# Eight loads of the hidden activations in flight between two projections, and residual tiles at other times

**Profile.** How to read it: one execution, slowest core, us unless ns; L and a number is a source line. 1 busy time by engine, 2 the same in 40 slices (tenths; PEclk the granted TensorE clock), 3 DMA queues, 4 the chain that set the end, 5 groups by cost and what they waited for, 6 DMA issues and landing times.

```text
span 3042.4 us, 32605 instructions; the slowest of 8 cores (3025.8 to 3042.4 us)
## 1 busy us (share of the span) xinstructions
PE 2830.0 (93%) x12583; PEld 1294.5 (43%) x12748; DVE 1470.9 (48%) x1178; ACT 1263.8 (42%) x1126; POOL 72.5 (2%) x20
## 2 busy tenths in 40 slices
PE   6787599999999999999999998999869989989998
PEld 2343344444444444444444443444424434434443
DVE  4455422222344444444587777887554433433311
ACT  3666456666344444544344444454233312222101
POOL 0222200000000000000000000000000000000000
PEclk7777599999999999999999999999989999999999
DMA  7999689999677877777689887997699898887754
GB/s 241 319 315 318 216 290 327 324 338 317 224 243 249 276 234 264 247 241 247 223 294 287 295 294 262 317 294 247 191 288 285 265 286 245 253 267 244 242 187 152
DMA packets 238664, 809.85 MB, mean 266 GB/s; under 512 B 14128, under 2 KB 129136, under 8 KB 166128
## 3 DMA queue, kind: packets, MB, share of 16 engines
q1 hardware_dynamic: 203696, 740.65, 74.8%
q10 hardware_dynamic: 34816, 67.12, 7.4%
HBM read 648.33 MB, written 159.38 MB: 265 GB/s over the span
## 4 chain that ended last, share of the span: by engine, by line
PE 64%; DMA 21%; DVE 6%; issue 3%; DVEq 2%; ACT 1%; SPq 1%; POOL 1%; ACTq 0%; POOLq 0%
PE pA L674 20%; PE pB L674 19%; PE pA L710 11%; PE pB L710 11%; DMA wst<-gw 4%; DMA park<-sg_scr 3%; DMA hb<-vw 2%; DMA sg_scr<-sg 2%; DMA os<-ow 2%; DMA sg_scr<-park 2%; DMA wst<-h_scr 2%; DMA os<-vw 2%; DMA os<-oq_scr 2%; PE pB L567 1%; DMA out<-zb 1%
## 5 line engine op out<-in xcount | busy, mean ns | idle before, releaser
L674 PE MATMUL pB<-X,wq 128*128 128x512 bf16 x4012 | 895.1, 381 | 13.1 <-DVE sg L923 7.9
L674 PE MATMUL pA<-X,wq 128*128 128x512 bf16 x4015 | 892.4, 380 | 15.3 <-DVE wq L857 5.3
L674 PEld LDWEIGHTS pB<-X,wq 128*128 128x128 bf16 x4096 | 401.7, 98 | 495.8 <-issue 16.5
L674 PEld LDWEIGHTS pA<-X,wq 128*128 128x128 bf16 x4096 | 400.8, 98 | 496.8 <-issue 16.1
L1200 ACT ACTIVATE hq<-wst 128x512 f16<-128x512 int32 x256 | 145.8, 621 | 415.3 <-DVE wst L1014 411.3
L710 PE MATMUL pB<-os,hq 128*128 128x512 fp8e4 x1216 | 274.9, 387 | 30.4 <-ACT hq L1200 21.0
L710 PE MATMUL pA<-os,hq 128*128 128x512 fp8e4 x1184 | 267.9, 387 | 19.5 <-ACT hq L1200 11.8
L1239 ACT ACTIVATE habs<-hb 128x2048 f32<-128x2048 f32 x63 | 120.2, 1909 | 390.6 <-DVE hmax L898 216.5
L1163 ACT ACTIVATE wst<-wst,cols 128x2048 int32<-128x2048 f32 x128 | 254.0, 1987 | 19.5 <-DVEq L838 17.7
L1176 ACT ACTIVATE os<-os,cols 128x2048 int32<-128x2048 f32 x64 | 128.0, 2002 | 266.1 <-DMA os<-ow 266.1
L1014 DVE TENSOR_TENSOR wst<-wst,park 128x1024 int32<-128x1024 f32 x128 | 153.4, 1222 | 171.4 <-DMA wst<-h_scr 169.7
(11 more groups left out here) (138 smaller groups left out, 1788.2 us busy)
## 6 DMA issues: line engine op xcount, KB each, us to landing
os<-ow SPq DMA_DIRECT2D x128, 1024.0 KB, 10.8
wst<-gw SPq DMA_DIRECT2D x124, 1024.0 KB, 12.6
os<-oq_scr SPq DMA_DIRECT2D x75, 1024.0 KB, 8.3
wst<-vw SPq DMA_DIRECT2D x64, 1024.0 KB, 9.4
h_scr<-hb SPq DMA_DIRECT2D x64, 1024.0 KB, 11.6
wst<-h_scr ACTq DMA_DIRECT2D x128, 512.0 KB, 7.4
owb<-oq_scr SPq DMA_DIRECT2D x37, 1024.0 KB, 7.8
os<-vw SPq DMA_DIRECT2D x32, 1024.0 KB, 16.5
```

The costliest lines, as they stand in the source:

```text
L674: mm = e.matmul(ps[:, n * 512:(n + 1) * 512], wq[j % NWQ][:, k, :], X[:, k, n * 512:(n + 1) * 512], start=(k == 0), stop=(k == NK - 1))
```

**Old kernel.**

- median of 3 runs: 3044.78 us (3040.39 to 3044.99)
- profiled execution, its own time: 3043.95 us
- its span on the slowest core (core 2): 3042.4 us
- spans of the 8 cores: 3025.8 to 3042.4 us
- mean granted TensorE clock: 0.949 to 0.953 of full speed
- busy share: PE, DVE, ACT: 93%, 48%, 42%
- HBM traffic of a core: 648.33 MB read, 159.38 MB written, 265 GB/s

**Reference program.**

```python
def bit_linear(x, w, b):          # activations to 8 bits by token, weights to -1, 0, 1
    gamma_x = jnp.clip(jnp.max(jnp.abs(x), axis=-1, keepdims=True), 1e-05, None)
    x_dq = jnp.clip(jnp.round(x * 127.0 / gamma_x), -128.0, 127.0) * gamma_x / 127.0
    gamma_w = jnp.clip(jnp.mean(jnp.abs(w)), 1e-05, None)
    w_dq = jnp.clip(jnp.round(w / gamma_w), -1.0, 1.0) * gamma_w
    return jnp.einsum('bsd,hd->bsh', x_dq, w_dq) + b

x = layernorm(x + attn(x))                        # attn: low-rank products, a butterfly
h = silu(bit_linear(x, gate_w, gate_b)) * bit_linear(x, val_w, val_b)   # 8192 wide
x = layernorm(x + bit_linear(h, out_w, out_b))    # 2048 wide
```

**Patch.**

- `hs` has eight buffers in place of four for the first 32 pieces (group 0); the four new ones lie in `oqb`, which held the rounded output weights until they were stored. From group 1 on the first four are used.
- The first four loads are issued in job `NJ - 4`, the next four in job `NJ - 3`; before, four in job `NJ - 1`. During group 0 a load goes out when the piece eight before it has been rounded.
- The homes of `A22` and of the free buffer among the `hq` buffers change places, and rounding of piece 16 waits for all stores of h.
- Residual tiles 0 and 1 are loaded with the first weights of the output projection, in job `NJ - 2`; tiles 2 and 3 in the first two chunks of product 2 of group 0. Before, all four were loaded in chunks 2 and 3 of product 0.

```diff
+N0 = 32
+def hs_slot(r):
+    return r % (2 * NHS) if r < N0 else r % NHS
+def hs_turn(r):
+    return sum(hs_slot(x) == hs_slot(r) for x in range(r + 1))
+def hs_last(r):
+    return max([x for x in range(r) if hs_slot(x) == hs_slot(r)], default=-1)
...
-HOME = [dict(A11=0, A12=1, S2=2, S1=3, A21=4, S3=4, S4=5, A22=6, F=7)]
+HOME = [dict(A11=0, A12=1, S2=2, S1=3, A21=4, S3=4, S4=5, A22=7, F=6)]
...
+    hs += [oqb[i // 2][:, i % 2 * 4:(i % 2 + 1) * 4, :]
+           .rearrange("p q d -> p (q d)").bitcast(F32)
+           .rearrange("p (k t) -> p k t", t=512) for i in range(NHS)]
...
-    d_hs = sems("d_hs", NHS)
+    d_hs = sems("d_hs", 2 * NHS)
...
                 load_ow(2)
+                e.wait_ge(v_wq, NJ)
+                load_x1(0)
+                load_x1(1)
...
-                    if g == 0 and p == 0 and c == 2:
+                    if g == 0 and p == 2 and c < 2:
                         e.wait_ge(v_shrow, 2)
-                    if g == 0 and p == 0 and c >= 2:
-                        load_x1(2 * c - 4)
-                        load_x1(2 * c - 3)
+                        load_x1(2 + c)
...
         def load_hs(r):
...
-            if r >= NHS:
-                e.wait_ge(a_hq, r - NHS + 1)
-            e.dma_start(hs[r % NHS],
+            if hs_last(r) >= 0:
+                e.wait_ge(a_hq, hs_last(r) + 1)
+            if r in (NHS, NHS + 2):
+                e.wait_ge(st_oq[(r - NHS) // 2], 16 * (NH // 4))
+            e.dma_start(hs[hs_slot(r)],
...
         def round_h(r):
...
+            if r == N0 // 2:
+                e.wait_ge(st_h[0], 16 * (NH // 2))
+                e.wait_ge(st_h[1], 16 * (NH // 2))
...
-            if r >= 1 and r - 1 + NHS < len(RAWS):
+            if 1 <= r <= N0 - 2 * NHS:
+                load_hs(r - 1 + 2 * NHS)
+            if N0 - NHS < r <= len(RAWS) - NHS:
                 load_hs(r - 1 + NHS)
...
             elif j == NJ - 1:
-                e.wait_ge(v_wq, NJ)
-                for r in range(NHS):
-                    load_hs(r)
...
+            if j == NJ - 4:
+                e.wait_ge(v_wq, NJ - 2)
+                for r in range(NHS):
+                    load_hs(r)
+            if j == NJ - 3:
+                for r in range(NHS, 2 * NHS):
+                    load_hs(r)
```

More of the change, by code:

```diff
@@ L1012, in scale_h @@
             g, half, i = RAWS[r]
-            e.wait_ge(d_hs[r % NHS], slot_count(r, NHS))
-            e.tensor_tensor(hs[r % NHS].bitcast(I32), hs[r % NHS],
+            x = hs[hs_slot(r)]
+            e.wait_ge(d_hs[hs_slot(r)], 16 * hs_turn(r))
+            e.tensor_tensor(x.bitcast(I32), x,
                             shrow[:, g * 512:(g + 1) * 512].unsqueeze(1)
@@ L1185, in load_hs @@
                     e.wait_ge(st_h[x], 16 * ((done + 1 - x) // 2))
-            if r >= NHS:
-                e.wait_ge(a_hq, r - NHS + 1)
-            e.dma_start(hs[r % NHS],
+            if hs_last(r) >= 0:
[3 more added lines that the diff above has]
+            e.dma_start(hs[hs_slot(r)],
                         h_scr[k:k + 2, :, g * 512:(g + 1) * 512]
                         .rearrange("k p t -> p k t")
-                        ).then_inc(d_hs[r % NHS], 16)
+                        ).then_inc(d_hs[hs_slot(r)], 16)
         def round_h(r):
@@ L1197, in round_h @@
                 e.wait_ge(p_job, NJ)
-            x = hs[r % NHS].bitcast(I32)
+            if r == N0 // 2:
+                e.wait_ge(st_h[0], 16 * (NH // 2))
+                e.wait_ge(st_h[1], 16 * (NH // 2))
+            x = hs[hs_slot(r)].bitcast(I32)
             for n in range(2):
```

**After the run.** The kernel now needs 0.73% less time.

The changed kernel takes 3022.66 us (median of 4 runs, 3019.6 to 3026.85) against 3044.89 us before on the same chip: a ratio of 0.9927, 95% interval [0.9902, 0.9953], or 22 us less (14 to 30). The profiled execution took 3026.85 us, its span 3025.3 us, again on core 2; the mean of the eight spans fell from 3034.3 to 3013.8 us.

The account below looks back on a forecast made before the run. The prediction took loads of h to bound the part between the projections, with later products bound by TensorE. Bytes 22, plus depth and clock 5, minus 4 given back, made 23 us less: 3022 us, range 3011 to 3034.

Parts of the forecast that it names:

- What bounds the stretch: Between the two projections: loads of h set the end; TensorE waits only for rounded h, 34.7 us in 13 waits.
- The failed step: Between the projections: 6.3 MB of loads leave, worth 20 to 23 us at 272 to 318 GB/s.
- The estimate of 5 us for the depth: Between the projections: eight loads in flight fill the start and the clock falls less often, together an estimated 5 us.
- The two terms: Between the projections: 22 us for fewer bytes, and 5 us for eight loads in flight and the clock.
- Early loads: Four loads of h, 0.52 MB each, move ahead into the idle 2130 to 2145 us, taking 2.1 MB out.
- Tiles that leave the stretch altogether: Four residual tiles of 1.05 MB leave the part between the projections, two ahead, two behind: 4.2 MB.
- The clock: Between the projections: the clock, 0.74 to 0.81 between waits, falls less often; part of the estimated 5 us.
- What is given back: Behind the part between the projections: tiles 2 and 3 load beside the next group's h and weights, costing an estimated 4 us.
- The way to the other side: Early loads block ScalarE's silu and rounding, late tiles hold weights, TensorE waits some 30 us: 3052 us; slower had chance 0.03.

**Why the prediction's size was right and its account of it was not.**

The main cause of the gain is the depth, the number of loads of h in flight at once. With eight instead of four, and the residual tiles and the first loads issued when they were before (the new homes of `A22` and the free buffer and the wait before piece 16 stay in), the kernel took 0.9946 [0.9926, 0.9966] of the time before: 16.5 us (10 to 23), where the whole change took 22 us (14 to 30) off. In the stretch between the projections (from the first copy of the scales to the taking of product 1, mean of 8 cores) the rate of the DMA engines rose from 261 to 294 GB/s, and the stretch fell from 111.0 to 98.3 us at the same 29 MB. With all of the change but the depth, nothing measurable came off (0.9990 [0.9967, 1.0013]).

**What bounds the stretch.** The prediction said that loads of h set its end and that TensorE has time to spare. That held: TensorE's waits for rounded h fell from 37.6 to 10.2 us (mean of 8 cores). But it then took the rate of before as nearly given and counted bytes, and the rate itself hung on how many loads were in flight: 248 to 261 GB/s with four, for 24.7 to 29.0 MB in the stretch, and 273 to 302 GB/s with eight. The sign was in the profile before: in four of the seven windows from 2172 to 2275 us the DMA engines were only 75, 78, 84 and 77% busy, in a stretch in which VectorE waited for loads of h. With eight loads in flight the same bytes went through at 94%.

**The failed step: 6.3 MB fewer at 272 to 318 GB/s are 20 to 23 us, and the depth and the clock an estimated 5.** With the early loads and the moved residual tiles but only four loads in flight behind them, the stretch held 4.3 MB less, its rate fell to 248 GB/s, it shrank by 11.7 us, at least 4.7 us of which were lost again behind it, and the time fell by nothing that can be measured (0.9990 [0.9967, 1.0013], 10 us at the most). With the residual tiles moved alone the time did not fall either (1.0006 [0.9987, 1.0024]). The estimate of 5 us for the depth was 12.7 us of the stretch when measured alone, and 18.3 us on top of the other parts. So in the stretch alone the bytes and the depth are worth about the same, each by itself (11.7 and 12.7 us) and on top of the other (17.3 and 18.3); only the depth shows in the time by itself. The two terms erred in opposite directions, and it is luck that their sum, 27 us off the stretch, came so close to the 30.0 us measured.

**Why the parts are worth more together.** TensorE needs rounded h and weights. With four loads in flight it waited for h alone. With eight it waited for both: with the tiles left in the middle of the stretch 16.6 us were for weights, which share SyncE's queue with the tiles; with the tiles moved, 4.5 us. Depth alone took 12.7 us off the stretch, the moved tiles alone 8.7, both 25.5. The Trainium skill, page "DMA: Bandwidth & Descriptors", section "Issuing engines are not separate DMA queues", says that transfers started by different engines run on the same 16 DMA engines and interleave. The trace agrees: in the run with the changed loads of h alone, on core 2 from 2200 to 2276 us, the two queues took 48.0 and 44.5% of the DMA engines' time, and the residual tiles took 21 to 32 us to land (median by buffer).

**Early loads.** The prediction put the first four loads of h into 15 us near the end of the first projection in which the DMA engines stood idle. They did go there (272 GB/s in place of 5). But the stretch gained only 4.5 us by issuing the loads early on top of depth and moved tiles, and none without the moved tiles (98.5 against 98.3 us); the time shows neither.

**Tiles that leave the stretch altogether.** So the prediction said of the four residual tiles; two did not quite. Tiles 0 and 1 were issued from 2163 us on, because the issue of the weights ahead of them took 9.69 us (timeline of the kernel after, core 2), and landed 11 to 16 us later, partly inside the stretch, which begins at 2173.5 us on that core. Its bytes fell by 5.2 MB in the mean, not 6.3.

```profile
2153.68 9.69 SPq L495 DMA_DIRECT2D owb<-oq_scr  x1
2163.46 6.25 SPq L485 DMA_DIRECT2D wst<-x_scr  x2
```

**The clock.** The prediction had it fall less often. TensorE's mean granted clock in the stretch rose from 0.856 to 0.917 of full speed (1 is the level of 2.4 GHz, one half that of 1.2 GHz), and TensorE's busy time in it fell from 74.3 to 66.9 us on core 2. The depth did not bring it: with depth alone the clock was 0.850 and the stretch still 12.7 us shorter. It rose where the tiles were moved (0.884 and 0.897 with four loads in flight, 0.900 and 0.917 with eight) and not where they were left in the stretch (0.841 and 0.850 with eight loads in flight). What the higher clock is worth in time, no run separates from the shorter waits that came with it.

**What is given back.** The prediction took 4 us off the gain because tiles 2 and 3 come back behind the stretch. Measured: 3 us behind the stretch with the whole change, and product 2 grew from 26.7 us before (27.6 with the tiles left in the stretch) to 31.8 us. With the two tiles moved one product further, product 2 fell by 3.8 us and product 3 grew by 5.4 (cores 4 to 7). This is in part why moving the tiles alone brought nothing: 8.7 us off the stretch, 4.7 us back; the 4 us left lie at the edge of that run's interval (0.9987).

**The way to the other side.** It was feared that loads issued earlier on ScalarE's queue would block its work, and that the late tiles would hold the weights until TensorE waited some 30 us. The early loads took 1.98 and 3.28 us of issue beside two activations that gaps followed (core 2), and the time from the last gate tile to the scales stayed at 13.4 us on every core. For weights TensorE waited 4.8 us in the stretch (mean of 8 cores) and 3.3 us in the two products behind it (core 2).

**What to carry to other kernels.**

When an engine waits for loads while the DMA engines show gaps, count the loads in flight before the bytes: here taking 2.7 to 4.3 MB out of such a stretch left its rate at 248 to 257 GB/s and nothing measurable came off the time, and more buffers raised the rate to 294 GB/s. Once they do, look at what shares the other queue, since here the next wait was there: the four residual tiles between the weights cost 8.7 us of the stretch with four loads of h in flight, and with eight 12.8 us, as much as the depth gained (12.7). To attribute a gain with several parts, run the parts alone and also all but one: here the depth alone kept 16.5 of the 22 us, and with all but the depth nothing measurable remained, although the stretch was 11.7 us shorter. So read the stretch and the time both.

**What the runs showed of the hardware.**

With four loads of 0.52 MB in flight on ScalarE's queue, beside weights of 1.05 MB three ahead on SyncE's, a core moved 248 to 261 GB/s in the stretch with its DMA engines 80 to 83% busy, for 24.7 to 29.0 MB; with eight, 273 to 302 GB/s at 87 to 98%. The price of the depth is latency: the median from issue to landing of a load of h rose from 6.5 us (before) to 9.8 and 10.3 us with the depth alone, and to 10.9 and 12.3 us with depth and moved tiles (by buffer, core 2). The issue itself can take long as well: SyncE stood 10.98 us in the issue of one tile with the loads of h changed alone, and 9.69 us in that of one load of weights with the whole change; in the kernel before, the issues of tiles and of these weights took 0.36 to 2.69 us from 2140 to 2280 us (core 2). The Trainium skill, page "DMA: Bandwidth & Descriptors", section "Specifications", gives about 358 GB/s as HBM's limit for a core. No run here averaged that over the stretch: 302 GB/s at 98% busy (mean of 8 cores) was the most.
